# Layer-0 window attention: the scores go to two alternating pairs of full PSUM banks, one row group after the other, and the subtraction moves down VectorE's order

### Which function is being tuned?

```python
scores = jnp.einsum('bhnqd,bhnkd->bhnqk', qb, kw) * scale
t = jnp.arange(2 * W)
s_ = jnp.arange(W)[:, None]
n = jnp.arange(nb)[:, None, None]
valid = (t <= s_ + W) & (t >= s_ + 1) & (n * W - W + t >= 0)
scores = jnp.where(valid, scores, NEG)
attn = jax.nn.softmax(scores, axis=-1)
out = jnp.einsum('bhnqk,bhnkd->bhnqd', attn, vw)
...
x = x + s * g
```

### Which lines change?

The mask and score matmuls of unit w write the two whole banks 2b and 2b+1, b being the parity of the unit; head group g goes to bank g // 2, and to its left half for g even and its right half for g odd. The wait for subtract is one for unit w-2 where it was for unit w-1, and it and the mask matmuls (two of 512 columns where there were four of 256) now come ahead of the waits for the queries and keys. The eight score matmuls are issued by row group, in the order 0, 2, 1, 3, both pairs of a group together, where before one pair went over all four groups and then the other. Group 1 waits until group 0 is finished, and group 3 until group 2 is. On VectorE, subtract moves down past project_v, block_out and block_moments of the slot, and the prepared-ahead operation moves to ahead of largest.

```diff
--- before.py
+++ after.py
@@ -730,21 +730,23 @@
 
         def scores(w):
             c, b, i, t = k.l0_unit(w)
-            sc, kT = k.bank(0, 4), k.kT0[c % 2]
+            sc, kT = k.bank(2 * b, 2), k.kT0[c % 2]
             mask = k.mask0_rest if i else k.mask0_first
+            k.after(T, k.l0_sub, w - 1)
+            for half in range(2):
+                k.mm(sc[:, half, :], k.identb[:, :],
+                     mask[:, :].unsqueeze(1).broadcast_to([P, 4, 2 * W]), stop=False)
             T.wait_ge(k.l0_qx.sem, w + 1)
             T.wait_ge(k.l0_k.sem, 2 * c + b + 1)
-            k.after(T, k.l0_sub, w)
-            for g in range(4):
-                k.mm(sc[:, g, 0:2 * P], k.identb[:, :],
-                     mask[:, :].unsqueeze(1).broadcast_to([P, 2, 2 * W]), stop=False)
-            for pair in range(2):
-                for g in range(4):
-                    rows = slice(32 * g, 32 * g + 32)
-                    m = k.mm(sc[:, g, pair * P:(pair + 1) * P], t["qx"][rows, 2 * pair:2 * pair + 2, :],
+            for g in (0, 2, 1, 3):
+                rows = slice(32 * g, 32 * g + 32)
+                if g in (1, 3):
+                    T.wait_ge(k.l0_sc.sem, 4 * w + (1 if g == 1 else 2))
+                for pair in range(2):
+                    col = (g % 2 * 2 + pair) * P
+                    m = k.mm(sc[:, g // 2, col:col + P], t["qx"][rows, 2 * pair:2 * pair + 2, :],
                              kT[rows, b, i * W:i * W + 2 * W], start=False)
-                    if pair:
-                        m.then_inc(*k.l0_sc.up())
+                m.then_inc(*k.l0_sc.up())
 
         def turn_p(w, half):
             c, b, i, t = k.l0_unit(w)
@@ -948,15 +950,14 @@
         def largest(w):
             c, b, i, t = k.l0_unit(w)
             V.wait_ge(k.l0_sc.sem, 4 * w + 4)
-            k.step(V.tensor_reduce(t["mx"].rearrange("p (g n) -> p g n", n=2), k.bank(0, 4)[:, :, 0:2 * P]
-                                   .rearrange("p g (n t) -> p g n t", t=P), AX.X, ALU.max))
+            k.step(V.tensor_reduce(t["mx"][:, :], k.bank(2 * b, 2).rearrange("p a (g t) -> p (a g) t", t=P),
+                                   AX.X, ALU.max))
 
         def subtract(w):
             c, b, i, t = k.l0_unit(w)
             k.after(V, k.l0_pT, 2 * (w - 3))
-            V.tensor_tensor(t["p"][:, w // 2 % 2, :, :].rearrange("p (g n) t -> p g n t", n=2),
-                            k.bank(0, 4)[:, :, 0:2 * P].rearrange("p g (n t) -> p g n t", t=P),
-                            t["mx"].rearrange("p (g n) -> p g n", n=2).unsqueeze(3).broadcast_to([P, 4, 2, P]),
+            V.tensor_tensor(t["p"][:, w // 2 % 2, :, :], k.bank(2 * b, 2).rearrange("p a (g t) -> p (a g) t", t=P),
+                            t["mx"][:, :].unsqueeze(2).broadcast_to([P, 8, P]),
                             ALU.subtract).then_inc(*k.l0_sub.up())
 
         def divide(w):
@@ -1095,12 +1096,10 @@
             for c in due(13):
                 block_scale(c, 0, 2)
                 block_scale(c, 1, 2)
+            if s >= -4:
+                next(ahead, None)
             if 0 <= s < k.UNITS0:
                 largest(s)
-            if 0 <= s < k.UNITS0:
-                subtract(s)
-            if s >= -4:
-                next(ahead, None)
             for c in due(-11):
                 project_v(c, 1, 0)
             for c in due(11):
@@ -1110,6 +1109,8 @@
             for c in due(14):
                 block_out(c, 0, 2)
                 block_out(c, 1, 2)
+            if 0 <= s < k.UNITS0:
+                subtract(s)
             for c in due(6):
                 block_moments(c, 0, 0)
                 block_moments(c, 1, 0)
```

### What did one profiled run look like?

The page is one execution under the profiler, slowest core; times in us unless marked ns, Lnnn a source line. Parts: engine busy times, 40 slices in busy tenths (PEclk is TensorE's granted clock), DMA queues, the critical chain, the costliest instruction groups (busy, mean ns, idle before and its releaser), DMA issues. The chain is left out here.

```text
span 2917.6 us, 53452 instructions
## 1 busy us (share of the span) xinstructions
PE 2756.9 (94%) x17910; PEld 2042.3 (70%) x17910; DVE 2300.6 (79%) x4760; ACT 2018.2 (69%) x4630; POOL 725.6 (25%) x709
## 2 busy tenths in 40 slices
PE   6999898999999999999787899999999999999997
PEld 4777675666666677778575677777777777777776
DVE  5988886566557555455585999999999999999997
ACT  3556553655645454343275799999989999999997
POOL 2111101101201100000152233433434343343342
PEclk9999999999999999899898999999999999999999
DMA  2000001000000000000210222323232322323221
GB/s 60 2 5 25 21 16 55 1 1 1 1 1 1 1 1 1 1 1 1 72 50 22 56 63 53 80 68 81 64 80 63 80 65 61 76 62 82 54 55 44
DMA packets 79764, 111.55 MB, mean 38 GB/s; under 512 B 16198, under 2 KB 32777, under 8 KB 79497
## 3 DMA queue, kind: packets, MB, share of 16 engines
q1 hardware_dynamic: 75522, 105.77, 14.9%
q10 hardware_dynamic: 3974, 2.37, 0.3%
HBM read 34.43 MB, written 6.55 MB: 14 GB/s over the span
## 5 line engine op out<-in xcount | busy, mean ns | idle before, releaser
L75 PE MATMUL banks<-lower 128*128 128x128 f32 (+2 forms) x2688 | 508.7, 355 | 0.9 <-DVE lower L1480 0.5
L75 PEld LDWEIGHTS banks<-lower 128*128 128x128 f32 (+1 forms) x2688 | 345.4, 194 | 165.0 <-issue 163.8
L79 PE MATMUL banks<-ident,scratch 128*128 128x128 f32 x2432 | 398.1, 274 | 16.2 <-DVE scratch L83 11.5
L3347 DVE CUSTOM_DVE_ANT_0 scratch<-scratch,tb,coef 128x512 f32<-128x512 f32 (+3 forms) x512 | 397.4, 812 | 0.8 <-ACT scratch L3432 0.8
L79 PEld LDWEIGHTS banks<-ident,scratch 128*128 128x128 f32 x2432 | 295.1, 142 | 113.5 <-issue 95.5
L75 PE MATMUL banks<-scratch 128*128 128x256 f32 (+3 forms) x1088 | 357.1, 433 | 8.9 <-ACT scratch L3028 8.9
L75 PEld LDWEIGHTS banks<-n,pt 128*128 128x128 f32 x2560 | 311.5, 192 | 56.1 <-ACT pt L3454 47.8
L75 PE MATMUL banks<-n,pt 128*128 128x128 f32 x2560 | 345.1, 278 | 4.3 <-ACT moe L3473 4.2
L83 DVE SCALAR_TENSOR_TENSOR scratch<-scratch,tb 128x512 f32<-128x512 f32 (+3 forms) x512 | 345.5, 695 | 0.0
L3518 POOL TENSOR_TENSOR normed<-normed,aT 128x512 f32<-128x512 f32 x128 | 174.0, 1359 | 567.2 <-DVE normed L3308 484.5
L3442 ACT ACTIVATE scratch<-scratch,mn 128x512 f32<-128x512 f32 (+3 forms) x512 | 285.5, 564 | 0.0
(11 more groups left out here) (432 smaller groups left out, 5194.5 us busy)
## 6 DMA issues: line engine op xcount, KB each, us to landing
scratch<-normed SPq DMA_DIRECT2D x512, 128.0 KB, 2.4
tb<-head_rows SPq DMA_DIRECT2D x16, 512.0 KB, 7.4
tb<-head_rows SPq DMA_DIRECT2D x32, 256.0 KB, 7.5
turn<-head_turns SPq DMA_DIRECT2D x32, 128.0 KB, 3.5
xs<-in_x SPq DMA_DIRECT2D x8, 256.0 KB
head_turns<-loads SPq DMA_DIRECT2D x8, 256.0 KB, 2.5
head_turns<-rotation SPq DMA_DIRECT2D x8, 256.0 KB, 2.5
w<-in_L_Wqk SPq DMA_DIRECT2D x8, 256.0 KB, 3.2
```

What stands on the lines that cost most here:

```text
L75: return self.T.matmul(out, lhsT, rhs, start=start, stop=stop, skip_group_check=True)
L79: return self.T.matmul(out, in_, self.ident[0:n, 0:n], start=start, stop=True, is_transpose=True, skip_group_check=True)
L3347: x = V.tensor_tensor_reduce(y, y, view(hd["tb"][:, e, 2, i * P + 127:i * P + 128], [[-1, n]]), k.coef[:, h:h + 1], 3e38, ALU.add, ALU.min ...
```

### How long did it take before?

| | before |
|---|---|
| median of 3 runs | 2917.55 us (2914.35 to 2919.25) |
| the profiled execution | 2919.25 us, span 2917.6 us |
| mean granted TensorE clock | 0.973 |
| TensorE matmul busy | 2756.9 us (94%) |
| VectorE busy | 2300.6 us (79%) |
| ScalarE busy | 2018.2 us (69%) |
| GpSimd busy | 725.6 us (25%) |
| units of layer 0, first and last `largest` start | 41.3 us and 463.0 us |

### What did the forecast say?

It took TensorE to set the period in layer 0 slots without feed-forward work: 45 to 58 us added over 64 units, less 15 to 20 hidden and 6 to 10 given back, net about +25, 2943 us (2912 to 2968, 8 in 10).

### What happened to the run time?

Slower: a run takes 0.92% more time than it did.

The changed kernel takes 2945.37 us (median of 4 runs, 2941.64 to 2952.41), beside 2918.4 us for the kernel before on the same chip: a ratio of 1.0092, 95% interval 1.0063 to 1.012. It is slower by about 27 us. The profiled execution took 2948.47 us with a mean granted clock of 0.974.

What follows compares the result with a forecast made beforehand.

Steps and rivals of the forecast that it cites:

- In a slot without feed-forward work TensorE sets the period, so the length of the scores is on the path: Layer 0: values, mask, scores, turn_o, turn_p and 0.69 us of waiting for ScalarE's copy make a 5.17 us period.
- Issued by row group, matmuls of one group stand behind each other and only the borders overlap, hence 1.4 to 1.65 us: Layer 0 scores: 13 of 16 records at 107 to 128 ns each, from 0.73 us, so +0.7 to +0.9 us a unit.
- can add to it: Layer 0 scores: the two new waits can lengthen them beyond +0.7 to +0.9 us a unit; no separate size given.
- Slots bound by VectorE may hide about a third: Layer 0 slots where VectorE normalises feed-forward blocks: 15 to 20 us of the 45 to 58 us added may disappear.
- The looser bank wait and the mask give back 6 to 10 us: TensorE, layer 0: removes 6.3 us of waiting for the previous subtract and two mask matmuls, perhaps 0.05 us a unit.
- The later subtract could work against this by delaying the exponential: VectorE's order in layer 0: moving subtract later could work against the gain from alternating banks; no size given.
- The way to the other side: Layer 0: alternating banks shrink the engines' 30 to 42 us idle more than scores grow; about 2905 us, faster at 0.14.

### Why the time was forecast well, and where the reason given was wrong

The forecast was 2943 us, 25 us above the time before; the changed kernel took 2945.37 us beside 2918.4. The number held, but one of its steps named the wrong part of the change, and one of its smaller terms wasn't seen.

**Main cause.** The two new waits among the score matmuls of layer 0 make the kernel slower. In the kernel before, the four groups of 32 partitions stream through TensorE side by side, and the scores of a unit take 0.73 us. The waits let group 1 start only when group 0 is finished and group 3 only when group 2 is, so there are two batches of two groups, and the scores take 1.53 us. With only the new order and the two waits put into the kernel before, the scores took 1.53 us and the kernel 2948.62 us beside 2916.03 (ratio 1.0101, 1.0075 to 1.0127); the whole change has 1.0092 (1.0063 to 1.012). In the traces of both kernels each batch of two groups takes 0.72 to 0.77 us, as long as all four groups together without a wait (0.73 to 0.75 us), and the two batches run one after the other. The 0.80 us can be split with one more kernel: a single wait in the middle that keeps four groups on each side gave 1.09 us, with halves of 0.50 us, so a stop costs 0.36 us. The other 0.44 us comes from having two groups side by side instead of four, each with twice as many matmuls behind each other.

**"In a slot without feed-forward work TensorE sets the period, so the length of the scores is on the path": right.** Such a slot grew from 5.17 to 5.97 us, by exactly the 0.80 us of the scores.

**"Issued by row group, matmuls of one group stand behind each other and only the borders overlap, hence 1.4 to 1.65 us": wrong in its mechanism.** This is the step that failed. With the new order alone put into the kernel before, the scores took 0.75 us and the kernel 2916.73 us beside 2913.93 (ratio 1.0019). Letting groups 0 and 2 take turns in the changed kernel left 1.52 us and 2946.37 us. TensorE doesn't keep the written order between row groups: in the kernel with the order alone, the four records that end a group are the last of the 16 to start, though three of them are written as the 4th, 8th and 12th. The size came out well by accident: 13 records at 107 to 128 ns in a row (128 was read from the values; no run here shows 107) happened to give nearly the same 1.5 us as two half-filled batches. The waits, which the forecast named only as something that "can add to it", were the whole step.

**"Slots bound by VectorE may hide about a third": right in size.** 63 periods of 0.80 us more would be 50 us. From the first to the last unit of layer 0 the traces show 35 us more, so 15 us, or 30%, disappeared. TensorE's idle time in this stretch fell from 34.8 to 21.1 us. With only the order and the waits put into the kernel before it fell to 19.5 us and the stretch grew by 37 us, so 13 us were hidden without the new banks.

**"The looser bank wait and the mask give back 6 to 10 us": not seen.** TensorE's 6.3 us of waiting for the subtraction did vanish from the trace. The mask matmuls gave nothing (0.60 us as four, 0.59 us as two). Two kernels with the same waits and the same order of VectorE show what the banks and masks are worth: the changed kernel with VectorE's old order has the ratio 1.0116 (1.0096 to 1.0135), and the kernel before with the order and the waits 1.0101 (1.0075 to 1.0127). The times can't tell them apart, and TensorE's idle time in layer 0 is the same, 19.0 and 19.5 us. So nothing here shows that the vanished wait shortened the kernel, though the times don't rule out a gain of a few us. That the sum still met the time is partly luck: in the single traces layer 0 lost 35 us, where the sum had 25, and the timed kernels differ by 27 us.

**"The later subtract could work against this by delaying the exponential": seen, and small.** VectorE's new order alone, put into the kernel before, gave a ratio of 1.0022 (1.0008 to 1.0036). In the trace of the changed kernel one subtraction starts 7.5 us after its largest, because block_out ahead of it waits for matmuls. With VectorE's old order put back into the changed kernel layer 0 was 8.5 us shorter in one trace, at a higher granted clock (0.99, and 0.97 in the changed kernel), but the timed kernel took 2944.49 us (ratio 1.0116), which doesn't separate it from the changed one.

**The way to the other side, about 2905 us if groups 0 and 2 overlap well,** didn't come about although they do overlap: looser banks can only give back waiting, and TensorE's waiting for the subtraction had been 6.3 us in all, against 50 us of added score time.

Sharing a bank between row groups is what brought the waits into the change. Leaving them out with shared banks would let unfinished groups write one bank together; that wasn't tried.

### What carries over to other kernels?

A wait between small matmuls on different row groups can cost more than the stop itself: it keeps everything behind it out of the batch ahead of it, and a batch of half the row groups took as long here as one of all four. Before packing more results into fewer PSUM banks, count the row groups that still run side by side, and compare that with the waiting that the packing removes (here 6.3 us in all against 0.80 us in each of 64 units). The Trainium skill, TensorE: Matmul & The Clock Gate, "Why this matters for your kernels", sends the outputs of matmuls packed by rows and columns to as many PSUM banks as there are row tiles. The kernel before does this for its row groups. What it saves can't be read from the two-bank kernel's 1.53 us, as four banks with the waits took 1.53 us too; no run here lets two row groups write one bank at once.

### What did the runs show of the hardware?

- The order in which the eight float32 matmuls (K of 32, 128 columns) on four row groups are issued made almost no difference: 0.73 us pair by pair, 0.75 us group by group. What made one was a wait in their midst: 1.09 us with four groups on each side, 1.53 us with two.
- What sets the length of such a batch is the number of records behind each other on one row group: two took 0.50 us (four groups side by side), four took 0.73 to 0.75 us with four groups and 0.72 to 0.77 us with two.
- With the same issue order, four records were alive in the first 0.1 us without the waits, and two with them, although the first four matmuls are the same in both and stand ahead of any wait. Without the waits, the record written 4th starts only with the last four of the 16. So what TensorE starts first depends on matmuls further back. The Trainium skill, TensorE: Matmul & The Clock Gate, "What overlaps and what doesn't", states that matmuls start and end strictly in program order; these starts don't fit that, and the measurement decides here (of the ends the profile has only modelled times). TensorE reaches at least to the eighth of the eight matmuls here; how much further, no run here shows.
- In the stretch from 120 to 460 us the mean granted clock was 0.99 before and 0.97 after. The clock fell to its lower level (1.2 GHz instead of 2.4) in a few places of both traces, in the changed kernel once right after TensorE had been idle for 2.06 us. There four feed-forward matmuls took 3.07 us, and 1.88 us at the full clock. With VectorE's old order in the changed kernel the granted clock was 0.99, as before the change, and the stretch of layer 0 was still 27 us longer, so the clock isn't the main cause.
